# An attention and mixture-of-experts block on eight cores: feed-forward units of four tiles, permutation matrices from one matrix, and another order of loading

## The chip, the cores and the metric

One Trainium2 chip, eight cores, one launch. Each core works on half of the tokens of one sequence; the cores don't talk to each other. The metric is the device time in microseconds of the slowest core.

## The reference

Input x is [4, 1024, 128] in float32. One transformer layer is computed, all in float32:

```python
x = x + attn(layernorm(x), W_attn, W_proj)     # 16 heads of 8
x = x + ffn(layernorm(x), gate_w, e_bias, up_w, down_w, shared_up_w, shared_down_w)
```

The attention doesn't see single keys. Keys and values are sums over aligned blocks of 4, 8, ..., 1024 tokens that have ended, and over the tail of the token's own block of 4. The feed-forward part has 32 experts of 64 hidden units and a shared one of 256. A router (sigmoid, best 4 of 8 groups, best 6 experts, weights normalised and times 2.5) gives each token 32 weights, most of them zero. All experts are computed for all tokens:

```python
h = relu(x @ up.T) ** 2            # 32*64 + 256 = 2304 hidden units
h = h * weight_of_its_expert       # the shared expert has none
y = h @ down
```

## The kernel before

A core gets 1024 tokens of x in 8 tiles of 128, of which 4 (the even ones, `T0`, `WT`) are its own and 4 are there for the sums over blocks only. Layernorm statistics, root and scaling are made for pairs of tiles (`stats`, `var`, `rstd`, `apply`, p = 0 to 3). The task `xs` multiplies a pair by 0/1 matrices (`sel_own`, `tail_sel`, `sel_other`, `ident`, held in `CST`) and `xse` evacuates the result to XALL. Two halves (h = 0, 1; two pairs each) are then projected: `pj`, `high` and `low` (a split in two float32r parts, COMPk and COMPq), `rep` (the permutation matrices `PERM` copy rows to the places of the heads, and the rows of `ROWS` are added), `rows_act` and `rows_dve` (to KA, QA). Attention has a pass for maxima (`max`, `red`) and one for the sums (`exp`, `expa`, `pv`).

From the attention on, all is done in two windows: w = 0 is three tiles (384 tokens), w = 1 the fourth (128). Each has its second layernorm (`xcx` to `xle`), router (`logits` to `comb`, `cT`, `cTe`), and a feed-forward part. Its 18 chunks of 128 hidden units are taken in units (`UNITS`): for w = 0 nine units of 2 chunks, for w = 1 one of 2 and four of 4 chunks. The first unit is the shared expert. A unit is: `up` on TensorE, three matmuls a chunk (high and low parts of weights and of x); `relu` and `sqa` on ScalarE; `wb` on TensorE, one matmul a chunk that spreads the expert weights over the chunk's rows; the product `had` on VectorE; `dn`, the down-projection, one float32 matmul for each chunk and tile, summed in PSUM bank 7 (w = 0) or 6 (w = 1). `fin` adds the residual into Y and SyncE stores it.

The order of instructions on every engine is made by a planner at build time (`work`, `plan`): each task has an engine, an estimated duration and its needs, and the planner places them by longest remaining way plus a table of hand-given corrections (`BIAS`). It also gives out the PSUM banks: one or a pair (`BANKS`) of a ring, each freed by the task in `FREED_BY`. Where TensorE would be idle it plans `fill` matmuls on zeros (line 782), which keep its clock up; thirteen wide ones run at the start (line 775). An engine's queue is strictly in that order.

The constants come in two transfers on ScalarE's queue: `cst` (four 128x128 matrices and selection columns, bf16) and `places` ([128, 512], bf16). Each of four `perm` tasks on ScalarE writes one group's permutation matrices, 512 columns, as PLACES times a column of 0 and 1:

```python
ins = act.activation(PERM[:, g, :, :].rearrange("p a r -> p (a r)"), PLACES[:, :], ACT.Copy, scale=group_sel[:, g:g + 1])
```

SyncE's queue loads x in order x0 (tiles 0, 1), xb (tiles 4 to 7), wsm, up, down; ScalarE's loads x1 (tiles 2, 3), cst, places, rows, bias.

Of the kernel before, what the change touches and what calls it, by code (L numbers as in the profile page):

```python
# [33 lines left out]
WIN = (3 * P, P)  # L34

# [22 lines left out]
def hidden(w, u):  # L58

    return ("had" if u else "sqa", w, u)  # L60
# [7 lines left out]
LANDING = (("x0", 4.8), ("x1", 0.5), ("cst", 0.8), ("xb", 0.8), ("wsm", 0.8), ("places", 0.5), ("rows", 1.3), ("bias", 0.6), ("up", 4.5), ("down", 4.0))  # L68


def work():
# [12 lines left out]
    put(("cste", 0), "act", act(4 * P), ("ld", "cst"))  # L84
    put(("identr", 0), "act", 0.2, ("ld", "cst"))
    put(("ghigh", 0), "act", 0.12, ("ld", "wsm"))
    put(("glow", 0), "dve", 0.11, ("ghigh", 0))
    put(("wpc", 0), "dve", 0.69, ("ld", "wsm"))
    for g in range(NG):
        put(("perm", g), "act", 0.61, ("ld", "places"), ("ld", "cst"))  # L90
    for p in range(SUPER):
        put(("stats", p), "dve", 0.4, ("ld", ("x0", "x1", "xb", "xb")[p]))
# [3 lines left out]
        put(("xs", p), "pe", 0.83, ("apply", p), ("cste", 0))  # L96
        put(("xse", p), "act", act(3 * P), ("xs", p))
    for h in range(2):
# [6 lines left out]
        for r in range(2):  # L105
            for t in "kq":
                eng = EVAC[h][t]
                put(("rep", h, t, r), "pe", 0.68 if eng == "act" else 0.46, ("low", h, t), ("perm", 2 * r + 1), ("ld", "rows"))
# [8 lines left out]
    for w in range(NW):  # L117
        n = WIN[w]
        put(("xc", w), "pool", 0.13 + n * 1.7e-3, ("apply", T0[w] + WT[w] - 1), ("split", 0, 3))
        for g in range(NG):  # L120
# [9 lines left out]
            put(("split", w, g), "pool", 0.48, ("mfin", w, g), ("mT",) + divmod(m - 2, NG) if m >= 2 else None)  # L130
# [34 lines left out]
        put(("cTe", w), "act", act(n), ("cT", w))  # L165
# [3 lines left out]
        for u in range(NU[w]):  # L169
            cols = len(UNITS[w][u]) * n  # L170
            put(("up", w, u), "pe", 3 * len(UNITS[w][u]) * fast(n) + 0.04, ("xle", w), *[("wlow", k) for k in range(PIECES)])
            put(("relu", w, u), "act", act(cols), ("up", w, u))
            put(("sqa", w, u), "act", act(cols) + 0.025, ("relu", w, u))
            if u:
                put(("wb", w, u), "pe", len(UNITS[w][u]) * fast(n) + 0.03, ("cTe", w), ("sel", 0), ("sqa", w, u))
                put(("had", w, u), "dve", dve(cols), ("wb", w, u))
            put(("dn", w, u), "pe", len(UNITS[w][u]) * WT[w] * f32mm(P), hidden(w, u), ("ld", "down"), ("oevac", w, 1))
        put(("fin", w), "dve", 0.26 * WT[w], ("dn", w, NU[w] - 1), ("x1", w), ("r2", w))
        put(("yst", w), "sp", 2.3, ("fin", w))
        if w == 0:  # L180
            put(("sel", 0), "pool", 1.85, ("ld", "cst"), ("split", 0, 3))
# [6 lines left out]
BANKS = {"max": 2, "exp": 2}  # L188
BANKS.update({k: 1 for k in ("xs", "pj", "rep", "vch", "tkv", "tq", "mT", "oT", "aT", "xcx", "vs", "logits", "cT", "proj", "up", "wb")})
FREED_BY = {"max": ("red",), "exp": ("expa",), "xs": ("xse",), "vch": ("vev",), "tkv": ("tkve",), "tq": ("tlg",), "mT": ("madd",), "oT": ("ao",),  # L190
            "aT": ("aTe",), "xcx": ("xle",), "vs": ("v2",), "logits": ("sco",), "pj": ("low",), "cT": ("cTe",), "proj": ("x1",), "up": ("relu",),
            "wb": ("had",)}
# [6 lines left out]
def banks(name):  # L199

    return 2 if name[0] in ("up", "wb") and name[1] == 0 else BANKS.get(name[0], 0)


def freed_by(name):

    if name[0] == "rep":
# [4 lines left out]

SUMS = {("oT", 0, 1): (6, "new"), ("oT", 1, 1): (6, "new"), ("dn", 0, 0): (7, "adds"), ("dn", 0, NU[0] - 1): (7, "shut"),
        ("dn", 1, 0): (6, "adds"), ("dn", 1, NU[1] - 1): (6, "shut")}
# [11 lines left out]
ARRAY = {"max": 0.5, "exp": 0.5, "xs": 0.75, "logits": 0.12, "vs": 0.02, "oT": 0.33, "aT": 0.33, "mT": 0.33, "cT": 0.33, "pv": 0.82, "rep": 0.85, "xcp": 0.85}  # L225
NARROW = {"up": 0.5, "wb": 0.5}
# [963 lines left out]
```

## Time and profile before

| | us |
|---|---|
| time, median of 3 runs | 108.74 |
| lowest and highest | 108.33, 119.69 |
| the profiled execution | 109.01 |
| its span, slowest core (5) | 107.2 |
| its fastest core (4) | 103.2 |

Busy times on core 5: TensorE 100.6 us (94% of the span), VectorE 67.1, ScalarE 59.2, GpSimd 20.5. The matmuls' ends are modelled and overlap, so a busy TensorE isn't one at its peak; the distance between starts tells more. Of a group of instructions of one line only the first start is given, with the busy time of all. Transfers are shown on the queue that issues them (SPq is SyncE's, ACTq ScalarE's).

### The profile page before, as it was taken

Reading aid. Unit: us, or ns where it says so; the run is one execution under the profiler, and the core shown is the slowest. Engines: PE = TensorE matmul, PEld = TensorE weight load, DVE = VectorE, ACT = ScalarE, POOL = GpSimd, SP = SyncE. Lnnn points to the kernel's source line nnn. Section 1 sums busy time; section 2 is a strip of 40 time slices with the busy share of each in tenths; the row PEclk is TensorE's granted clock in tenths of the full one; section 3 lists DMA queues with packets and bytes.
Section 4 is the critical chain, followed back from the end, with each engine's and each line's share of the span. In section 5 each row is a group of like instructions: output and inputs, shape, how many; then the busy total and the mean of one; then the engine's idle time right before and its main releaser. Section 6 shows DMA issues by size and latency. Waiting matters only on the chain.

```text
span 107.2 us, 2662 instructions; the slowest of 8 cores (103.2 to 107.2 us)
## 1 busy us (share of the span) xinstructions
PE 100.6 (94%) x1012; PEld 81.6 (76%) x1012; DVE 67.1 (63%) x195; ACT 59.2 (55%) x103; POOL 20.5 (19%) x50
## 2 busy tenths in 40 slices
PE   5999199999999999989999999999999999999991
PEld 2369079978866555636587789999999999999990
DVE  5768022789999999599696343888814499700301
ACT  0530475545663657796888772687899996000000
POOL 6223200000063876914203011020000000000000
PEclk9999957999999999999999999999999999999999
DMA  2899960000000000000000000000000000000010
GB/s 86 145 310 309 322 241 0 6 3 0 0 0 6 0 0 6 0 3 0 6 0 9 0 0 6 0 0 3 0 6 0 0 0 0 6 0 0 0 73 24
DMA packets 1740, 4.21 MB, mean 39 GB/s; under 512 B 320, under 2 KB 1088, under 8 KB 1472
## 3 DMA queue, kind: packets, MB, share of 16 engines
q1 hardware_dynamic: 1008, 3.29, 9.3%
q10 hardware_dynamic: 720, 0.76, 3.4%
q8 instruction: 8, 0.13, 0.5%
q14 instruction: 4, 0.03, 0.1%
HBM read 3.79 MB, written 0.26 MB: 38 GB/s over the span
## 4 chain that ended last, share of the span: by engine, by line
PE 56%; DVE 5%; issue 2%; ACT 1%; DVEq 0%; ACTq 0%
PE ring L923 15%; PE ring L905 11%; PE ring L769 8%; PE ring L912 4%; PE ring L760 4%; PE ring L747 2%; PE ring L755 2%; PE ring L894 1%; ACT PT L676 1%; PE ring L844 1%; PE ring L863 1%; PE ring L743 1%; DVE MXR L1054 1%; PE ring L887 1%; DVE SCO L949 1%
## 5 line engine op out<-in xcount | busy, mean ns | idle before, releaser
L1054 DVE TENSOR_REDUCE MXR<-ring 128x2 f32<-128x256 f32 (+3 forms) x32 | 24.8, 818 | 2.5 <-PE ring L747 2.1
L676 ACT ACTIVATE PT<-ring 128x768 f32<-128x768 f32 (+1 forms) x24 | 20.5, 881 | 8.9 <-PE ring L760 8.5
L923 PE MATMUL ring<-WDN,HID 128*128 128x128 f32 x144 | 16.6, 275 | 0.0
L923 PEld LDWEIGHTS ring<-WDN,HID 128*128 128x128 f32 x144 | 16.4, 192 | 0.0
L1097 DVE TENSOR_TENSOR HID<-HID,ring 128x768 f32<-128x768 f32 (+1 forms) x12 | 9.6, 860 | 5.3 <-PE ring L912 5.3
L707 ACT ACTIVATE HID<-ring 128x768 f32<-128x768 f32 (+2 forms) x14 | 10.1, 719 | 2.3 <-PE ring L905 2.3
L905 PE MATMUL ring<-XH,WUH 128*128 128x384 f32 (+1 forms) x36 | 11.3, 314 | 0.0
L769 PE MATMUL ring<-PT,VA 128*32 128x128 f32 (+2 forms) x224 | 11.2, 323 | 0.0
L905 PE MATMUL ring<-XL,WUH 128*128 128x384 f32 (+1 forms) x36 | 11.0, 305 | 0.0
L905 PE MATMUL ring<-XH,WUL 128*128 128x384 f32 (+1 forms) x36 | 11.0, 305 | 0.0
L747 PE MATMUL ring<-KA,QA 30*128 30x128 f32 (+3 forms) x64 | 9.8, 379 | 0.0
L760 PE MATMUL ring<-QA,KA 32*128 32x128 f32 (+2 forms) x112 | 9.8, 300 | 0.0
L712 ACT ACTIVATE HID<-HID 128x768 f32<-128x768 f32 (+2 forms) x14 | 9.6, 743 | 0.0
L1105 DVE SCALAR_TENSOR_TENSOR Y<-ring,RVAR,X 128x128 f32<-128x128 f32 x4 | 1.2, 347 | 11.0 <-PE ring L923 11.0
L769 PEld LDWEIGHTS ring<-PT,VA 128*32 128x32 f32 x224 | 5.6, 109 | 3.0 <-issue 2.0
L602 POOL TENSOR_TENSOR MS<-MALL,zeros 128x12 fp32r<-128x12 f32 (+1 forms) x8 | 1.7, 210 | 30.5 <-DVE MALL L1061 30.5
L782 PE MATMUL ring<-zeros 128*128 128x256 bf16 x47 | 7.0, 279 | 0.0
L760 PEld LDWEIGHTS ring<-QA,KA 32*128 32x128 f32 x112 | 7.0, 190 | 0.0
L905 PEld LDWEIGHTS ring<-XH,WUH 128*128 128x128 f32 x36 | 6.8, 190 | 0.0
L905 PEld LDWEIGHTS ring<-XL,WUH 128*128 128x128 f32 x36 | 6.8, 190 | 0.0
L905 PEld LDWEIGHTS ring<-XH,WUL 128*128 128x128 f32 x36 | 6.8, 190 | 0.0
L775 PE MATMUL ring<-zeros 128*128 128x512 bf16 x13 | 5.7, 632 | 1.1 <-POOL zeros L562 1.1
(140 smaller groups left out, 177.1 us busy)
## 6 DMA issues: line engine op xcount, KB each, us to landing
HID<-in_up SPq DMA_DIRECT2D x1, 1152.0 KB, 11.3
WDN<-in_down SPq DMA_DIRECT2D x1, 1152.0 KB, 13.9
ROWS<-in_rows ACTq DMA_DIRECT2D x1, 320.0 KB, 14.0
WSM<-in_wsm SPq DMA_DIRECT2D x1, 272.0 KB, 6.4
X<-in_x SPq DMA_DIRECT2D x1, 256.0 KB, 5.7
out<-Y SPq DMA_DIRECT2D x1, 192.0 KB, 1.9
CSTB<-in_cst ACTq DMA_DIRECT2D x1, 146.0 KB, 5.8
X<-in_x ACTq DMA_DIRECT2D x1, 128.0 KB, 2.7
```

Of the source, the lines that this page charges most:

```text
L676: ins = act.activation(PT[:, m % NPT, 2 * (j % 2):2 * (j % 2) + 2, 0:cols], pair("exp", *k)[:, :, 0:cols], ACT.Exp, scale=SCALE)
L707: ins = act.activation(dst, src, ACT.Relu)
L712: ins = act.activation(hid(w, u), hid(w, u), ACT.Square)
L747: ins = pe.matmul(bank[:, b, at:at + cols], QA[Q * e:Q * e + R_MAX, g, P * i:P * i + P], KA[Q * e:Q * e + R_MAX, g, 0:cols], start=False, ...
L760: ins = pe.matmul(bank[:, b, at:at + nt], KA[Q * e:Q * e + Q, g, P * c:P * c + P], QA[Q * e:Q * e + Q, g, q0:q0 + nt], start=False, stop=T ...
L769: ins = pe.matmul(opsum[Q * e:Q * e + Q, t0:t0 + nt], VA[:, v0:v0 + Q], PT[:, PT_INDEX[w, g, n] % NPT, e, at:at + nt], start=(c == 0 and s ...
L775: pe.matmul(opsum, zeros_b[:, 0:P], zeros_b[:, :], start=True, stop=True)
L782: pe.matmul(ring[:, bank, 0:2 * P], zeros_b[:, 0:P], zeros_b[:, 0:2 * P], start=(state == "new"), stop=(state == "new"), skip_group_check= ...
L905: ins = pe.matmul(chunk_bank("up", w, u, n), wa[:, P * j:P * j + P], xa[:, window(w)], start=(m == 0), stop=(m == 2), skip_group_check=True)
L923: ins = pe.matmul(dsum[w][:, P * i:P * i + P], hid(w, u)[:, h0:h0 + P], WDN[:, j, :], start=(u == 0 and n == 0 and i == 0), stop=(u == NU[ ...
L1054: ins = dve.reduce_max(MXR[:, i, pair_heads(j)], pair("max", *k)[:, :, at:at + cols], AX.X)
L1097: ins = dve.tensor_tensor(dst, dst, weights, ALU.mult)
```

## The change

1. Feed-forward units. The first three units (`EARLY`) stay as they were: `up`, `wb` and so on for 384 tokens, and their own tasks for the fourth tile (`upn`, `relun`, `sqan`, `wbn`, `hadn`), the shared unit alone and units 1 and 2 together. Units 3 to 8 are made for all 512 tokens at once. They wait for the second layernorm and the router of both windows and take two full banks. The down-projections of the fourth tile get tasks of their own (`dnn`), which read the wide units. HID becomes one tensor [chunk, token]; the up weights land in its first part.
2. Permutation matrices. PERM is cleared by a memset on GpSimd, and six ScalarE copies of 128 columns write one matrix of places into its parts (`SPREAD`). The memsets of MS and CT leave the head of GpSimd's queue and become planned tasks (`msz`, `ctz`).
3. Loading. `csta` (sel_own, tail_sel, places) comes second on SyncE's queue, `cstb` (sel_other, identity, expert columns) second on ScalarE's; the second half of x comes as x2 behind csta and x3 behind cstb. PLACES is no transfer of its own. The copy of the 0/1 matrices to float32 is shared by ScalarE (`cste`, 256 columns) and VectorE (`cstd`, 256), and `xs` waits for both.
4. The planner's landing times, ready times and BIAS table are new, so the order of work differs throughout.

```diff
+EARLY = 3
+UNITS = ((NCH - 2, NCH - 1),) + tuple((2 * u, 2 * u + 1) for u in range(NCH // 2 - 1))
+NARROW_UNITS = (UNITS[0], sum(UNITS[1:EARLY], ()))
+NU = len(UNITS)
+NARROW_SUMS = NARROW_UNITS + UNITS[EARLY:]
+def unit_cols(u):
+    return WIN[0] if u < EARLY else TOKENS
+SPREAD = ((0, 0), (0, 2), (1, 1), (2, 0), (2, 1), (3, 2))
...
-    put(("cste", 0), "act", act(4 * P), ("ld", "cst"))
+    put(("cste", 0), "act", 0.35, ("ld", "ca"))
+    put(("cstd", 0), "dve", 0.34, ("ld", "cb"))
-    for g in range(NG):
-        put(("perm", g), "act", 0.61, ("ld", "places"), ("ld", "cst"))
+    for n in range(len(SPREAD)):
+        put(("perm", n), "act", 0.22, ("ld", "ca"))
+    put(("msz", 0), "pool", 0.75)
+    put(("ctz", 0), "pool", 0.55)
...
+    for u in range(NU):
+        n, k = unit_cols(u), stage(u)
+        cols, ready = 2 * n, [0] if u < EARLY else [0, 1]
+        put(("up", k, u), "pe", 6 * fast(n) + 0.04, *[("xle", w) for w in ready], *xl)
+        put(("relu", k, u), "act", act(cols), ("up", k, u))
+        put(("sqa", k, u), "act", act(cols) + 0.025, ("relu", k, u))
+        if u:
+            put(("wb", k, u), "pe", 2 * fast(n) + 0.03, *[("cTe", w) for w in ready], ("sel", 0), ("sqa", k, u))
+            put(("had", k, u), "dve", dve(cols), ("wb", k, u))
+        put(("dn", 0, u), "pe", 2 * WT[0] * f32mm(P), hidden(u), ("ld", "down"), ("oevac", 0, 1))
...
             sp.dma_start(X[:, 0:2, :], a["x"][:, 0:2, :]).then_inc(s_ld["x0"], 16)
-            sp.dma_start(X[:, 4:, :], a["x"][:, 4:, :]).then_inc(s_ld["xb"], 16)
+            sp.dma_start(CSTA[:, :], a["csta"]).then_inc(s_ld["ca"], 16)
+            sp.dma_start(X[:, 4:6, :], a["x"][:, 4:6, :]).then_inc(s_ld["x2"], 16)
             sp.dma_start(WSM[:, :], a["wsm"]).then_inc(s_ld["wsm"], 16)
...
-            pool.memset(MS[:, :, :, :].bitcast(f32), 0.0).then_inc(s_init, 1)
-            pool.memset(CT[:, :].bitcast(f32), 0.0).then_inc(s_init, 1)
+            pool.memset(PERM[:, :, :, :].bitcast(f32), 0.0).then_inc(s_perm, 1)
...
-            act.dma_start(CSTB[:, :], a["cst"]).then_inc(s_ld["cst"], 16)
-            act.dma_start(PLACES[:, :], a["places"]).then_inc(s_ld["places"], 16)
+            act.dma_start(CSTB[:, :], a["cstb"]).then_inc(s_ld["cb"], 16)
+            act.dma_start(X[:, 6:, :], a["x"][:, 6:, :]).then_inc(s_ld["x3"], 16)
             act.dma_start(ROWS[:, :], a["rows"]).then_inc(s_ld["rows"], 16)
...
-                    ins = act.activation(PERM[:, g, :, :].rearrange("p a r -> p (a r)"), PLACES[:, :], ACT.Copy, scale=group_sel[:, g:g + 1])
+                    part, block = SPREAD[k[0]]
+                    act.wait_ge(s_ld["ca"], 16)
+                    act.wait_ge(s_perm, 1)
+                    ins = copy(PERM[:, :, part, :].rearrange("p g (e r) -> p g e r", r=Q)[:, :, :, HS * block:HS * block + HS], places)
...
                     wait_done("cste", 0)
+                    wait_done("cstd", 0)
...
+                elif kind == "cstd":
+                    dve.wait_ge(s_ld["cb"], 16)
+                    ins = dve.tensor_copy(CST[:, 2 * P:], CSTB[:, 0:2 * P])
```

## Rows read from the trace of the kernel before

**Rows 1.** Cores: us from first to last instruction, mean granted TensorE clock.
```profile
core 5: 107.2 us, clock 0.984
...
core 7: 103.7 us, clock 0.984
```

**Rows 2.** Chain that ended last, core 5: start us, us, engine, line.
```profile
71.43 5.32 PE ring L905 x30
...
91.41 13.46 PE ring L923 x120
```

**Rows 3.** Table of stretches, core 5: length, busy by engine, PEclk, DMA share, GB/s.
```profile
92.00:105.00 13.00, 12.86 (x116) 12.66 (x114) 2.03 (x6) 0.00 (x0) 0.00 (x0) 1.00 0.04 15
```

**Rows 4.** Time line of core 5, first 23 us: start us, busy us, engine, line.
```profile
1.14 0.74 POOL L567 MEMSET MS<- 128x768 f32 x1
...
9.43 0.27 PE L794 MATMUL ring<-CST,XN 128*128 128x128 f32 x1
...
12.08 0.72 ACT L642 ACTIVATE PERM<-PLACES,CSTB 128x512 fp32r<-128x512 bf16 x1 [3.82 <-DMA PLACES<-in_places]
...
22.15 0.38 ACT L625 ACTIVATE COMPk<-ring 128x256 fp32r<-128x256 f32 x1 [0.30 <-PE ring L802]
```

**Rows 5.** Time line of core 7, first 18 us, ScalarE.
```profile
7.05 0.31 ACT L625 ACTIVATE identr<-CSTB 128x128 fp32r<-128x128 bf16 x1 [2.45 <-DMA CSTB<-in_cst]
...
7.27 0.61 ACT L625 ACTIVATE CST<-CSTB 128x512 f32<-128x512 bf16 x1
...
8.11 0.72 ACT L642 ACTIVATE PERM<-PLACES,CSTB 128x512 fp32r<-128x512 bf16 x1
...
10.18 1.94 ACT L642 ACTIVATE PERM<-PLACES,CSTB 128x512 fp32r<-128x512 bf16 x3
...
17.21 0.38 ACT L625 ACTIVATE COMPk<-ring 128x256 fp32r<-128x256 f32 x1 [0.30 <-PE ring L802]
```

**Rows 6.** Transfers of core 5: queue, count, KB, us from issue to landing.
```profile
HID<-in_up SPq DMA_DIRECT2D x1, 1152.0 KB, 11.3
...
ROWS<-in_rows ACTq DMA_DIRECT2D x1, 320.0 KB, 14.0
...
PLACES<-in_places ACTq DMA_DIRECT2D x1, 128.0 KB, 10.3
```

**Rows 7.** Transfers of core 7, the same columns.
```profile
PLACES<-in_places ACTq DMA_DIRECT2D x1, 128.0 KB, 6.4
```

**Rows 8.** Table of stretches of core 5, columns as in rows 3.
```profile
10.20:13.60 3.40, 0.94 (x9) 0.60 (x7) 0.26 (x4) 1.52 (x4) 0.70 (x1) 1.00 0.94 312
13.60:17.00 3.40, 3.34 (x12) 3.02 (x13) 0.67 (x3) 1.78 (x3) 0.00 (x0) 0.53 0.50 172
```

**Rows 9.** Table of stretches of core 7.
```profile
44.20:50.00 5.80, 5.56 (x81) 2.98 (x81) 3.38 (x8) 3.63 (x6) 1.27 (x6) 0.82 0.01 3
```

**Rows 10.** Time line of core 5, up matmuls of 384 (26 apart) and 128 columns (20).
```profile
71.90 0.34 PE L905 MATMUL ring<-XH,WUH 128*128 128x384 f32 x1
...
76.42 0.33 PE L905 MATMUL ring<-XH,WUL 128*128 128x384 f32 x1
...
78.98 0.27 PE L905 MATMUL ring<-XH,WUH 128*128 128x128 f32 x1
...
81.21 0.28 PE L905 MATMUL ring<-XH,WUL 128*128 128x128 f32 x1
```

**Rows 11.** Time line of core 5, fourth tile's layernorm and weights, three tiles' output.
```profile
65.44 0.28 ACT L625 ACTIVATE OS<-ring 128x128 f32<-128x128 f32 x1 [1.66 <-PE ring L769]
...
70.57 0.28 DVE L1085 TENSOR_TENSOR XL<-ring,XH 128x128 fp32r<-128x128 f32 x1
...
78.89 0.27 ACT L625 ACTIVATE CT<-ring 64x128 fp32r<-64x128 f32 x1
...
100.88 0.87 DVE L1105 SCALAR_TENSOR_TENSOR Y<-ring,RVAR,X 128x128 f32<-128x128 f32 x3 [7.82 <-PE ring L923]
```

**Rows 12.** Page, costliest groups: busy us, mean ns of one, idle before, releaser.
```profile
L1097 DVE TENSOR_TENSOR HID<-HID,ring 128x768 f32<-128x768 f32 (+1 forms) x12 | 9.6, 860 | 5.3 <-PE ring L912 5.3
```

More of the change, by code:

```diff
@@ L168, in work @@
         put(("r2", w), "dve", 0.08, ("v2", w))
[L169 to L179, printed above, removed]
         if w == 0:
-            put(("sel", 0), "pool", 1.85, ("ld", "cst"), ("split", 0, 3))
+            put(("sel", 0), "pool", 1.85, ("ld", "cb"), ("split", 0, 3))
             for k in range(PIECES):
@@ new lines, in work @@
+    for v, chunks in enumerate(NARROW_SUMS):
+        cols = len(chunks) * P
+        if v < len(NARROW_UNITS):
+            put(("upn", 1, v), "pe", 3 * len(chunks) * fast(P) + 0.04, ("xle", 1), *xl)
+            put(("relun", 1, v), "act", act(cols), ("upn", 1, v))
+            put(("sqan", 1, v), "act", act(cols) + 0.025, ("relun", 1, v))
+            if v:
+                put(("wbn", 1, v), "pe", len(chunks) * fast(P) + 0.03, ("cTe", 1), ("sel", 0), ("sqan", 1, v))
+                put(("hadn", 1, v), "dve", dve(cols), ("wbn", 1, v))
+        put(("dnn", 1, v), "pe", len(chunks) * f32mm(P), narrow_hidden(v), ("ld", "down"), ("oevac", 1, 1))
@@ L199, in banks @@
 def banks(name):
-    return 2 if name[0] in ("up", "wb") and name[1] == 0 else BANKS.get(name[0], 0)
+    return BANKS.get(name[0], 0)
 def freed_by(name):
@@ L266 @@
+    ('xs', 0): -45.5, ('xs', 1): 78.1, ('xs', 2): -69.6, ('xse', 0): -63.5, ('xse', 1): -1.6, ('xse', 2): -53.6, ('yst', 0): 107.8,
+    ('yst', 1): 62.4,
 }
@@ L504, in build @@
         CT = sb("CT", [P, BANK], f32r)
-        HID = [sb(f"HID{w}", [P, NCH * WIN[w]]) for w in range(NW)]
-        WUP = HID[1]
+        HID = sb("HID", [P, NCH * TOKENS])
+        WUP = HID[:, 0:NCH * P]
+        HIDT = HID[:, :].rearrange("p (c t) -> p c t", t=TOKENS)
         Y = sb("Y", [P, SUPER, C])
@@ L908, in _ @@
                     _, u = k
-                    wait_done("cTe", w)
                     wait_done("sel", 0)
-                    for n, j in enumerate(UNITS[w][u]):
-                        ins = pe.matmul(chunk_bank("wb", w, u, n), SEL[:, P * j:P * j + P], CT[:, window(w)], start=True, stop=True)
+                    if kind == "wb":
+                        wait_done("cTe", 0)
+                    if kind == "wbn" or u >= EARLY:
+                        wait_done("cTe", 1)
+                    tokens = window(1) if kind == "wbn" else slice(0, unit_cols(u))
@@ L913, in _ @@
+                    bank = narrow_bank("wbn", u)[0] if kind == "wbn" else wide_bank("wb", u)[0]
+                    for n, j in enumerate((NARROW_UNITS if kind == "wbn" else UNITS)[u]):
+                        ins = pe.matmul(bank[:, n, :], SEL[:, P * j:P * j + P], CT[:, tokens], start=True, stop=True)
                 else:
                     _, u = k
-                    wait_done(*hidden(w, u))
+                    chunks, units = (UNITS[u], NU) if kind == "dn" else (NARROW_SUMS[u], len(NARROW_SUMS))
@@ L917, in _ @@
+                    wait_done(*(hidden(u) if kind == "dn" else narrow_hidden(u)))
                     if u == 0:
```

226 lines of the change are left out of this document (127 added, 99 removed).

## The prediction

> **What bounds the kernel now.** I read the spans of the eight cores first, because the time is that of the slowest. Core 5 (and core 1 with it) needs 107.2 us, core 7 103.7 us, and all run the same program [rows 1]. The profiled execution took 109.01 us, so 1.8 us lie outside the span of 107.2; the median of the runs shown is 108.74, 0.3 lower. My sum is made against 109.01, and its result needs no shift larger than that 0.3.
>
> Next I read the chain that ended last. From 71.4 to 104.9 us it is TensorE and nothing else: up-projection matmuls, broadcast matmuls of the expert weights, then 13.46 us of nothing but down-projection records, then the last 128 columns of output [rows 2]. The table by stretches says the same from the other side: from 92 to 105 us TensorE is busy 12.86 of 13.00 while ScalarE has nothing left and VectorE 2.0 us [rows 3]. So in the feed-forward part every nanosecond taken from TensorE comes off the end, and the other engines have some 13 us in hand.
>
> Then I asked why core 5 is slower than core 7, with the time lines of the first 23 us. On core 5 TensorE ends the matmuls of the first x tile pair at 9.7 us, but ScalarE can't evacuate them: the first permutation matrix (L642) stands ahead in its queue and waits 3.82 us for PLACES, until 12.08 [rows 4]. On core 7 PLACES has landed when ScalarE asks, the same instruction runs at 8.11, and nothing is held up [rows 5]. The list of transfers gives the reason: PLACES takes 10.3 us from issue to landing on core 5 and 6.4 on core 7; ROWS, behind it in ScalarE's queue, takes 14.0 and in_up, a transfer of SyncE's queue, 11.3 [rows 6, 7]. The wait is paid twice. TensorE has only 0.94 us of work between 10.2 and 13.6, and the granted clock of the following stretch is 0.53 [rows 8]: 1.2 instead of 2.4 GHz for most of it. The first evacuation of the second half (COMPk) starts at 22.15 on core 5 and at 17.21 on core 7 [rows 4, 5], 4.9 us apart. From there core 5 needs 107.2 - 22.15 = 85.05 us to its end. Core 7 needs 86.5; it has a stretch at 0.82 near 47 us that core 5 hasn't [rows 8, 9]. So the second part is as good as rigid, 85.05 us, and one loss of clock costs 1.5 us.
>
> **The change, part by part.**
>
> *Feed-forward units.* 18 chunks of 128 hidden units each have 3 up matmuls, and 16 of them one broadcast matmul, over 384 columns (three tiles) and again over 128 (the fourth tile). Units past the third hold 12 chunks; for them 12 x 4 = 48 pairs of 384 and 128 columns become 48 matmuls of 512. Durations in the trace overlap, so I take the distance of starts. 384 columns: (76.42 - 71.90) / 26 = 173.8 ns. 128 columns: (81.21 - 78.98) / 20 = 111.5 ns [rows 10]. At 2.4 GHz, 384 columns are 160 ns, so 13.8 are fixed, and 512 columns should take 213.3 + 13.8 = 227 ns. A pair is 285.3, the gain 58 ns, times 48 = 2.8 us. Bounds from the same rows: a line through 128 and 384 gives 173.8 + 128 x (62.3 / 256) = 205 ns, and a gain of 3.9 us; pure proportion gives 4/3 x 173.8 = 232, and 2.6. I take 2.8, since the narrow ones sit on a floor and the wide ones don't.
>
> The rows say that a matmul of 128 columns is no cheaper than 111.5 ns [rows 10]. The Trainium skill (TensorE: Matmul & The Clock Gate, "Back-to-back issue gap") has for the isolated case a gap of N/2.4 + 2.5 ns. By that, 128 columns cost 56 ns and 384 and 512 cost 162 and 216, so the merge would save 2 ns a pair and, as an estimate from that page, 0.1 us in all. The trace doesn't follow it here: each of these matmuls brings a new stationary matrix, and 111.5 was measured. What the rule would make of the time is the rival "no gain in the units" below.
>
> The down-projection stays at 72 fp32 matmuls, recorded as 144 of about 112 ns (13.46 / 120) [rows 2]. ScalarE and VectorE handle the same columns in fewer instructions. Their cover is the 13 us above; if it were gone, TensorE would wait for them.
>
> What is late next: six of nine units can start only when the fourth tile is normalised. Its chain runs from 65.44 to about 70.85 [rows 11], and TensorE fills it today with up matmuls of the first three tiles. After the change only 3 units x 6 = 18 of these are left (3.1 us), the sums of the shared unit (12 records, 1.3 us) and nine narrow router matmuls of the first window at the floor of 111.5 ns (1.0 us): 5.4 us against 5.4. I take 0; at worst the sums aren't ready and 1.3 us are idle. After 70.85 the remaining up matmuls are 36 x 0.227 + 18 x 0.1115 = 10.2 us, until about 81; the weights of the fourth tile were copied for TensorE at 78.89 in the run of before [rows 11], so the broadcasts have no wait.
>
> *The end.* Today the three tiles' result is written at 100.88 in 0.87 us, with 4 us of TensorE's work still ahead [rows 2, 11], and only one tile, 0.3 us by the same row, follows the last matmul. Now both sums need the last wide unit, so three tiles can follow it. I add 0.5 us.
>
> *Permutation matrices and constants.* ScalarE loses four scaled copies of 512 columns (1.94 for three of them [rows 5], so 2.6 us) and gets six copies of 128 columns. A copy of 128 columns (identr) holds the queue 0.22 us, 7.05 to 7.27 [rows 5], so six are 1.3 and strided writes might make 1.8: a gain of 1.3. Its copy of constants halves, 0.2 less. VectorE gets the other half, about 0.3, at a time when it waits for x anyway; it waits for cstb, and behind it in its queue are later x tiles, which land no earlier. GpSimd's memset of PERM has 2048 columns against 768 in 0.74 us [rows 4]: 2.0 us, from 1.14 to 3.1, done long before the first matrix. The two memsets that left the head of its queue (0.74 for MS) run later between inverse roots; if one is in the way, an x tile is late by 0.7 at most.
>
> *Transfers.* PLACES is gone; its data stands in csta, second in SyncE's queue. So the 3.82 us wait and the lost clock, 4.9 us on the slowest core, have no place left. In front of csta and cstb are 256 KB of x instead of up to 512; at the 312 GB/s of [rows 8] that is up to 0.8 us earlier for the matmuls of the first x tiles. x itself comes in four pieces, the second half about as late as the constants were. SyncE issues one transfer more, 0.4 us for what follows; in_up and in_down have slack. On core 7 the start thus shortens by 0.7 + 0.2 + 1.3 = 2.2 us. Bounds: 0.7 if ScalarE's time was hidden, 3.7 if the order of the work also closes the gaps that the planner left while it waited for PLACES.
>
> *Sum.* 107.2 - 4.9 = 102.3; -2.2 = 100.1; -2.8 = 97.3; +0.5 = 97.8; +1.5 for one loss of clock on the slowest core, as core 7 has it (it moves with each core's phase, and one of eight is likely to have it) = 99.3; +1.8 outside the span = 101.1. I say 101.0.
>
> **The rivals.**
>
> *The third transfer of ScalarE's queue is late again.* PLACES was third there; now x tile pair 3 is. If it lands at 12.0, as PLACES did, its chain (statistics, root, matmuls, evacuation) starts some 4 us after the 8 us at which the forecast has it, but it blocks the second half's work alone, and that of the first half runs meanwhile. I put half of the 4.9 back: 103.5. For it: the place in the queue. Against it: what ran beside PLACES was in_wsm and in_up, with 2 and 9 KB a row; beside x pair 3 runs x pair 2, with 1 KB. On that the Trainium skill (DMA: Bandwidth & Descriptors, "Queues, rings and completion order") says that each DMA engine goes round robin between queues, packet by packet. That agrees with PLACES being held while in_up was moving, and speaks against this rival, and for ROWS (2.5 KB a row) landing with in_wsm. If ROWS keeps its 14.0 us, the replication waits until 16 us, and the time is the same 103.5.
>
> *No gain in the units.* TensorE streams as before or waits 2.8 us for the fourth tile: 103.8.
>
> *Only the units gain.* The wait moves to another transfer as long: 109.0 - 2.8 + 0.5 = 106.7.
>
> *Slower.* The wide units run in series: a product of 768 columns is 860 ns [rows 12], 1.15 for 1024. With relu and square at the same price a unit leaves 3.4 us between its up matmuls and its sums; 16 records x 112 ns = 1.8 of them are filled by the sums of the unit before, 1.65 aren't. Six times that is 9.9, and the time 111. It decides from 1.6 us idle per unit. For it: a wide unit takes two full banks twice. Against it: three pairs of banks, the work of both windows ready at once, and ScalarE's 13 us in hand.
>
> **How the numbers follow.** Forecast 0.74 (its own range 98.5 to 103.0: start term 0.7 to 3.7, with or without the loss of clock). Late third transfer 0.12, at 103.5. No gain in the units 0.06, at 103.8, of which the rule of the isolated gap has 0.02. Only the units 0.04, at 106.7, which is 1.9% faster. Slower 0.04, at 111. The range is 98.5 to 104.2: it takes in the first three but for their edges. About 2% of the time, 2.2 us, can be told from no change; so faster 0.92, same 0.04, slower 0.04.
>
> **What the next profile would show.** Right: spans of the cores within 2 us; no ScalarE wait on a transfer after 8 us; COMPk of the second half at 14 to 16.5 us on all; 36 + 12 matmuls of 512 columns 227 ns apart; TensorE full from the first up matmul to the end; some 31 us there instead of 33.5. Wrong: a gap or a granted clock under 1 between 65 and 80 us, a wait of VectorE for x, of TensorE for ROWS, or starts 250 ns apart.

## The result and the profile after

| | before | after |
|---|---|---|
| median of 4 runs, us | 108.53 | 105.04 |
| lowest and highest | 108.04, 119.69 | 104.67, 110.87 |
| profiled execution, and span of its slowest core | 109.01, 107.2 | 104.89, 103.1 |

The ratio of the times is 0.968, with a 95% interval of 0.962 to 0.975: 3.2% faster. The forecast was 101.0 with a range of 98.5 to 104.2, so the gain is under half of what was forecast, and the time is outside the range. Most kernels here have some slow executions, mostly with a core at a low granted clock (the 110.87 above: core 3 at 0.906, 109.1 us), and the ratios, here and below, leave them out. 1.8 us lie outside the span again (104.89 - 103.1), so the missing time is inside it.

The cores of after, to be read against [rows 1]:

```profile
core 2: 99.8 us, clock 1.000
core 3: 103.1 us, clock 0.983
...
core 6: 102.6 us, clock 0.983
core 7: 102.1 us, clock 0.983
```

Five cores need 99.8 to 100.3 us, three need 102.1 to 103.1, and these three have lost clock. The prediction expected the spans within 2 us of each other; the spread was 4.0 us before (103.2 to 107.2) and is still 3.3.

To find the place I cut each span in two at the first maximum that VectorE takes for the attention (MXR): behind it the order of work is the same on every core. Before, on cores 7 and 5 (time lines of VectorE):

```profile
18.46 1.01 DVE L1054 TENSOR_REDUCE MXR<-ring 128x2 f32<-128x256 f32 x2
```

```profile
23.40 1.01 DVE L1054 TENSOR_REDUCE MXR<-ring 128x2 f32<-128x256 f32 x2
```

and after, on core 3:

```profile
21.87 1.94 DVE L1129 TENSOR_REDUCE MXR<-ring 128x2 f32<-128x256 f32 x4
```

From there to the end core 5 of before needs 107.2 - 23.40 = 83.8 us, core 3 of after 103.1 - 21.87 = 81.2. The same subtraction gives 81.2 to 81.3 on all eight cores of after: the second part gained 2.6 us. The first part gained 23.40 - 21.87 = 1.5 us on the slowest core, where 7.1 were forecast (4.9 + 2.2), and nothing on the best one: core 7 had 18.46 before, core 2 has 18.54 now.

**The second part.** The chain that ended last, core 3:

```profile
69.93 8.39 PE ring L972 x36
...
88.62 12.12 PE ring L995 x108
100.74 0.03 issue
100.77 0.35 DVE Y L1187
```

From 69.93, where the chain enters the wide units (their first up matmul starts at 69.78), to the last sum (100.74) TensorE has no gap, 30.8 us; before it was 71.43 to 104.87, 33.4 [rows 2]. The first wide unit starts 48.06 us behind MXR (69.93 - 21.87), where the stretch of before began 48.03 behind it (71.43 - 23.40), so nothing in between waits for the fourth tile. The time line of TensorE gives the pace of the up matmuls with 512 columns:

```profile
69.78 0.50 PE L972 MATMUL ring<-XH,WUH 128*128 128x512 f32 x1
...
75.20 0.39 PE L972 MATMUL ring<-XH,WUL 128*128 128x512 f32 x1
...
77.92 0.40 PE L972 MATMUL ring<-XH,WUL 128*128 128x512 f32 x1
```

There are 35 distances from 69.78 to 77.92, 233 ns each; the last 12, from 75.20, are 227 ns. In VectorE's time line the three tiles' output runs at 96.75, with 4 us of TensorE's work still to come, as before [rows 11]:

```profile
96.75 0.87 DVE L1187 SCALAR_TENSOR_TENSOR Y<-ring,RVAR,X 128x128 f32<-128x128 f32 x3 [6.02 <-PE ring L995]
```

**The first part.** ScalarE's time line of core 3, to be read against [rows 4, 5]:

```profile
5.59 1.29 ACT L674 ACTIVATE PERM<-CSTA 128x128 fp32r<-128x128 bf16 x6
6.79 0.29 ACT L674 ACTIVATE identr<-CSTB 128x128 fp32r<-128x128 bf16 x1
11.02 0.23 ACT L694 ACTIVATE WGB<-WSM 128x32 fp32r<-128x32 f32 x1 [3.94 <-DMA WSM<-in_wsm]
11.15 0.85 ACT L674 ACTIVATE XALL<-ring 128x384 f32<-128x384 f32 x2
...
20.63 0.39 ACT L674 ACTIVATE COMPk<-ring 128x256 fp32r<-128x256 f32 x1 [0.30 <-PE ring L864]
```

The permutation matrices are written by 6.9 us in 1.29 us for six, as forecast. But the wait in front of the first evacuation (XALL) is still there: 3.94 us, until 11.02. It stands on another instruction, WGB (task `ghigh`, the rounded half of the gate weights, which TensorE doesn't read before the router's matmuls at 65.8 us), and on another transfer, in_wsm. On core 5 of before the wait was 3.82 us, until 12.08 [rows 4]. WGB stood ahead of the first evacuation before the change too, between CST and PERM of [rows 5], as on core 7:

```profile
7.89 0.23 ACT L645 ACTIVATE WGB<-WSM 128x32 fp32r<-128x32 f32 x1
```

TensorE's time line of core 3 shows the consequence, and VectorE has a wait of 1.78 us for the same transfer (wmean, which also stands ahead of the variances of the second half of x):

```profile
8.93 0.82 PE L843 MATMUL ring<-zeros 128*128 128x256 bf16 x6
12.10 0.68 PE L898 MATMUL ring<-WSM,XALL 128*128 128x128 f32 x4 [2.36 <-ACT XALL L674]
```

```profile
11.02 0.29 DVE L1094 TENSOR_REDUCE wmean<-WSM 128x1 f32<-128x128 f32 x1 [1.78 <-DMA WSM<-in_wsm]
```

The table of stretches of core 3 (columns as in [rows 3]), to be read against [rows 8]:

```profile
6.00:8.00 2.00, 2.00 (x17) 1.62 (x16) 0.84 (x4) 1.08 (x6) 0.28 (x1) 1.00 0.86 202
8.00:10.20 2.20, 1.75 (x16) 1.41 (x15) 0.87 (x4) 0.00 (x0) 0.00 (x0) 1.00 1.02 311
10.20:13.60 3.40, 1.50 (x8) 1.32 (x9) 2.10 (x13) 0.99 (x3) 1.25 (x2) 0.91 1.00 311
13.60:17.00 3.40, 3.40 (x15) 2.96 (x14) 2.29 (x7) 1.36 (x3) 0.12 (x1) 0.59 0.64 250
```

TensorE idles 2.36 us and is then granted 0.59 of its clock from 13.6 to 17.0 us. From the first projection (12.10) to MXR core 3 needs 9.8 us; the cores that kept their clock need 8.15 (core 2: 10.39 to 18.54). In that stretch TensorE has no gap, and before it was no different: core 7 needed 18.46 - 10.38 = 8.1 us,

```profile
10.38 1.10 PE L829 MATMUL ring<-WSM,XALL 128*128 128x256 f32 x4
```

with three copies of 512 columns on ScalarE in it [rows 5]. So, as the work is ordered here, the moment of the first projection and the clock decide the first part, and what ScalarE saves behind that moment is worth nothing.

The transfers of core 3:

```profile
ROWS<-in_rows ACTq DMA_DIRECT2D x1, 320.0 KB, 9.9
WSM<-in_wsm SPq DMA_DIRECT2D x1, 272.0 KB, 8.9
```

and of core 5 of before:

```profile
WSM<-in_wsm SPq DMA_DIRECT2D x1, 272.0 KB, 6.4
```

Over the eight cores WSM takes 7.2 to 8.9 us from issue, 7.8 in the mean, where it took 6.2 to 7.8 before, 7.0 in the mean. ROWS takes 7.3 to 11.4, where it took 11.2 to 14.3. ROWS moved forward, WSM back, and the core has a use for WSM at 8 us and for ROWS not before 14.

### The profile page after: what moved, and what is told of

Same layout as the page of the kernel before. It is cut to its first block, busy times and chain, and to the rows that moved or that the text cites. A ratio compares the mean times of both kernels' runs of the same rounds, so it can differ in the third digit from the quotient of the medians.

```text
span 103.1 us, 2553 instructions; the slowest of 8 cores (99.8 to 103.1 us)
## 1 busy us (share of the span) xinstructions
PE 96.9 (94%) x955; PEld 75.8 (73%) x955; DVE 66.9 (65%) x193; ACT 56.6 (55%) x99; POOL 22.4 (22%) x51
## 4 chain that ended last, share of the span: by engine, by line
PE 59%; ACT 2%; DVE 1%; issue 1%; ACTq 0%
PE ring L995 16%; PE ring L972 13%; PE ring L830 9%; PE ring L821 4%; PE ring L983 4%; ACT PT L725 2%; PE ring L816 2%; PE ring L808 2%; PE ring L906 1%; PE ring L956 1%; PE ring L925 1%; PE ring L938 1%; PE ring L804 1%; PE ring L934 1%; PE ring L949 1%
## 5 line engine op out<-in xcount | busy, mean ns | idle before, releaser
L830 PE MATMUL ring<-PT,VA 128*32 128x128 f32 (+2 forms) x224 | 11.2, 323 | 0.0
L1171 DVE TENSOR_TENSOR HID<-HID,ring 128x1024 f32<-128x1024 f32 (+1 forms) x8 | 8.7, 1147 | 2.6 <-PE ring L983 2.6
L972 PE MATMUL ring<-XH,WUH 128*128 128x512 f32 (+2 forms) x24 | 8.8, 367 | 0.0
L757 ACT ACTIVATE HID<-ring 128x1024 f32<-128x1024 f32 (+1 forms) x9 | 8.4, 952 | 0.5 <-PE ring L972 0.4
L762 ACT ACTIVATE HID<-HID 128x1024 f32<-128x1024 f32 (+1 forms) x9 | 8.5, 980 | 0.0
L972 PE MATMUL ring<-XH,WUL 128*128 128x512 f32 (+2 forms) x24 | 8.4, 350 | 0.0
L972 PE MATMUL ring<-XL,WUH 128*128 128x512 f32 (+2 forms) x24 | 8.4, 349 | 0.0
L640 POOL TENSOR_TENSOR WUL<-HID,WUH 128x384 fp32r<-128x384 f32 x6 | 6.0, 1013 | 0.0
L843 PE MATMUL ring<-zeros 128*128 128x256 bf16 x38 | 5.9, 275 | 0.0
L816 PE MATMUL ring<-ROWS 32*128 32x128 bf16 (+1 forms) x48 | 5.4, 242 | 0.1
L816 PEld LDWEIGHTS ring<-ROWS 32*128 32x128 bf16 x48 | 2.2, 91 | 4.1 <-ACT PT L725 1.6
## 6 DMA issues: line engine op xcount, KB each, us to landing
HID<-in_up SPq DMA_DIRECT2D x1, 1152.0 KB, 12.1
```

The costliest lines, as they stand in the source:

```text
L640: ins = pool.tensor_tensor(WUL[:, cols], WUP[:, cols], WUH[:, cols].bitcast(f32), ALU.subtract)
L757: ins = act.activation(dst, src, ACT.Relu)
L762: ins = act.activation(units, units, ACT.Square)
L816: pe.matmul(spaced(bank, b, own_at, P), KS[Q * e:Q * e + Q, :], repeated(QS[Q * e:Q * e + Q, :], len(own_at)), start=True, stop=False, ski ...
L830: ins = pe.matmul(opsum[Q * e:Q * e + Q, t0:t0 + nt], VA[:, v0:v0 + Q], PT[:, PT_INDEX[w, g, n] % NPT, e, at:at + nt], start=(c == 0 and s ...
L972: ins = pe.matmul(bank[:, n, :], wa[:, P * j:P * j + P], xa[:, tokens], start=(m == 0), stop=(m == 2), skip_group_check=True)
```

## Experiments

All kernels are variants of the one before (names with b) or after (names with a). Times are medians of four executions if not said otherwise, and ratios are to executions of the kernel before on the same chip; "first projection" and "MXR" are the starts of these instructions on each core.

**1. The gain of the units, undone alone (a_split_columns).**

```diff
+                        for part in [slice(0, WIN[0]), window(1)] if kind == "up" and u >= EARLY else [tokens]:
+                            out = bank[:, n, part] if kind == "up" and u >= EARLY else bank[:, n, :]
...
+                                ins = pe.matmul(out, wa[:, P * j:P * j + P], xa[:, part], start=(m == 0), stop=(m == 2), skip_group_check=True)
...
+                        for part in [slice(0, WIN[0]), window(1)] if kind == "wb" and u >= EARLY else [tokens]:
```

> The changed kernel with one edit: each of the 48 matmuls of 512 columns is issued as one of 384 and one of 128 columns, in the same place of the order. Theory A (a matmul of 128 columns is held at a floor of about 111 ns): 48 times 58 ns, 2.8 us more, all of it at the end of the span, so 107.8 us and a ratio to before of 0.99 to 1.0. Theory B (only streamed columns count, and what the units gained came from their order): within 0.3 us of the changed kernel, 105 us.

Measured: 108.19 to 122.46, and in every execution some cores lost clock, in the one of 122.46 down to 0.791, so the times decide nothing. I read the four cores of the profile that kept it. Core 0 has MXR at 18.93 and a span of 102.8: 83.9 us behind MXR, where after has 81.2 and before 83.8; cores 1, 4 and 6 have 84.0. TensorE's time line shows the old pace:

```profile
67.99 0.34 PE L974 MATMUL ring<-XL,WUH 128*128 128x384 f32 x1
68.16 0.34 PE L974 MATMUL ring<-XH,WUL 128*128 128x384 f32 x1
68.34 0.23 PE L974 MATMUL ring<-XH,WUH 128*128 128x128 f32 x1
68.40 0.28 PE L974 MATMUL ring<-XL,WUH 128*128 128x128 f32 x1
68.51 0.27 PE L974 MATMUL ring<-XH,WUL 128*128 128x128 f32 x1
68.62 0.40 PE L974 MATMUL ring<-XH,WUH 128*128 128x384 f32 x1
```

It follows that the whole gain behind MXR is in the width of these 48 matmuls: everything else of the new units is in this kernel, and it is back at the 83.8 of before.

**2. The permutation copies of before, moved behind (b_perm_later).** All four stand on ScalarE behind the third evacuation.

```diff
+_act = [n for n in ORDER["act"] if n[0] != "perm"]
+_at = _act.index(("xse", 2)) + 1
+ORDER["act"] = _act[:_at] + [("perm", g) for g in range(NG)] + _act[_at:]
```

> The kernel before with one edit: ScalarE's four permutation copies, which wait for PLACES, stand behind the third evacuation of x instead of ahead of the first. Theory A (the loss of the slow cores is paid because a waiting instruction stands ahead of work that is ready): on the slow cores the first evacuation starts near 9.8 us instead of 12.7, the first maxima near 19.5 instead of 23.4, the granted clock stays near 1 before 20 us; 105 to 106 us, ratio to before 0.97 to 0.98. Theory B (the start is bound by the arrival of the data, wherever the wait stands): first maxima unchanged within 0.5 us, ratio 0.995 to 1.005.

Measured: 108.79 (108.63 to 108.96), no gain. The kernel before had a median of 108.96 on this chip, but its two fastest executions took 106.36 and 106.53, and against these the edit is 2.3 us slower. XALL now starts at 9.0 to 10.4 on all cores and the first projection at 10.4 to 11.8, yet MXR at 20.7 to 23.4. ScalarE of core 7:

```profile
10.18 0.49 ACT L628 ACTIVATE XALL<-ring 128x384 f32<-128x384 f32 x1 [0.26 <-PE ring L797]
...
13.86 2.55 ACT L645 ACTIVATE PERM<-PLACES,CSTB 128x512 fp32r<-128x512 bf16 x4
16.30 0.37 ACT L628 ACTIVATE COMPk<-ring 128x256 fp32r<-128x256 f32 x1
```

The wait is gone: on core 1, where PLACES took 10.4 us as on the slow cores of before, the first evacuation starts at 9.59 and the first projection at 10.96 (12.69 and 13.64 on core 1 of before). But 2.55 us of copies in a row now hold up COMPk. The edit traded one block for another, so it does not tell the price of the wait; number 3 moves less.

**3. Only the waiting copy moved (b_perm0_behind).** One task, `("perm", 0)`, goes from ahead of the first evacuation to behind the second.

```diff
+_act.remove(("perm", 0))
+_act.insert(_act.index(("xse", 1)) + 1, ("perm", 0))
```

> The kernel before with the one permutation copy that stands ahead of the first evacuation moved behind the second, nothing else. Theory A (place in the queue): on a core where PLACES lands at 12, first evacuation at 9.7 instead of 12.7, first projection near 11 instead of 13.7, first maxima at 20.5 to 21.5 instead of 23.4. Theory B (arrival): the maxima don't move, as the third evacuation waits in its place.

Measured: 105.67 and 107.02 in two executions beside 107.73 for the kernel before; the ratio is 0.993 (0.979 to 1.008), which can't be told from 1. The profiled one has spans of 102.7 to 103.9, all at full clock, where the profiled one of before had 103.2 to 107.2 [rows 1]. ScalarE of core 7, the slowest:

```profile
9.16 0.23 ACT L648 ACTIVATE WGB<-WSM 128x32 fp32r<-128x32 f32 x1
10.38 0.49 ACT L628 ACTIVATE XALL<-ring 128x384 f32<-128x384 f32 x1 [0.99 <-PE ring L797]
11.15 0.49 ACT L628 ACTIVATE XALL<-ring 128x384 f32<-128x384 f32 x1 [0.29 <-PE ring L797]
11.54 2.55 ACT L645 ACTIVATE PERM<-PLACES,CSTB 128x512 fp32r<-128x512 bf16 x4
```

No core has MXR later than 20.09 (23.40 before). But PLACES took 7.0 to 9.1 us here and on no core the 10.3 of before, so the case that the edit is for didn't occur. My account of before (the wait for PLACES and the clock lost to it) fits its profile, but the times don't establish it: in the second execution four cores were at clock 0.98. In this kernel WGB waits for in_wsm too, but here the transfer lands at 8.0 to 9.2 us and is hidden.

**4. The instruction that waits now, moved (a_ghigh_later, a_ghigh_fixed).** `ghigh` goes behind the first evacuations of KA on ScalarE, and on VectorE `wpc` (wmean) and `glow` move back too. In a_ghigh_later the two stand behind `low`, in a_ghigh_fixed further back, behind the first QA:

```diff
+move("act", ("ghigh", 0), ("rows_act", 0, "k", 1))
+move("dve", ("wpc", 0), ("rows_dve", 0, "q", 1))     # a_ghigh_later: ("low", 0, "q")
+move("dve", ("glow", 0), ("wpc", 0))
```

> The changed kernel with three tasks that wait for the small weights (in_wsm) moved back: the router weights' copy on ScalarE behind the first rows, its remainder and the centring of the projection on VectorE behind the first low parts. Theory A (they hold the evacuations of x and the statistics of its second half, which are ready): first evacuation near 8.3 us instead of 9.5 to 11.2, first projection at the landing of in_wsm, 1.1 us earlier on every core, first maxima 17.6 to 20.5 instead of 18.7 to 21.9; 1 us less, 104 us. Theory B (the projections need in_wsm anyway and nothing else was late): within 0.3 us of the changed kernel.

Measured: 104.72 and 105.97 (two others 110.86 and 111.18), no gain. XALL starts at 7.8 to 8.6, but `glow` needs `ghigh`, and that now runs late; VectorE of core 5:

```profile
16.05 0.19 DVE L1101 SCALAR_TENSOR_TENSOR WGB<-WSM,WGB 128x32 fp32r<-128x32 f32 x1 [2.29 <-ACT WGB L705]
```

This is a wait that my edit made, behind which QA is late.

> The changed kernel with the three tasks that wait for in_wsm moved back, this time with VectorE's two behind its own rows (after rows_dve of the first half), so that nothing waits for ScalarE's copy in turn. Theory A (the wait is only in the wrong place of two queues): first projection at the landing of in_wsm, first maxima 8.15 us after it, as on every core of the changed kernel with a full clock; 1.0 to 1.1 us less in the span of cores that keep the clock, none of it lost before 18 us; about 104 us. Theory B (the second half of x is what comes last): the distance from the projection to the maxima grows by what the projection gains, and the spans stay as in the changed kernel.

Measured, with that wait gone: 102.0, 102.9, 104.58 and 109.14, median 103.74, ratio 0.957 (0.945 to 0.968), made with the two lowest. In the profiled execution (104.58) MXR is at 18.1 to 18.7 on seven cores and at 20.30 on core 4, whose TensorE shows what is left:

```profile
11.74 0.68 PE L909 MATMUL ring<-WSM,XALL 128*128 128x128 f32 x4 [2.13 <-DMA WSM<-in_wsm]
```

The first projection multiplies by WSM. Where that transfer is late (9.5 us from issue on this core), no order of instructions brings it forward. From first projection to MXR every core needs 8.6 us here (18.14 - 9.59 on core 0), where 8.15 was expected: the moved tasks now run on VectorE just ahead of the first maximum, and cost 0.4 us there (core 0, MXR at 18.14):

```profile
16.68 0.28 DVE L1105 TENSOR_REDUCE wmean<-WSM 128x1 f32<-128x128 f32 x1
```

**5. The second half of x ahead of the projections (a_xs_first).** On top of a_ghigh_later, and thus with its wait on VectorE, to give TensorE work while WSM is awaited (the fill matmuls there go, and the waits for PSUM banks are adapted):

```diff
+for _n in (2, 3):
+    move("pe", ("xs", _n), ("xs", _n - 1))
+    move("act", ("xse", _n), ("xse", _n - 1))
```

> As the one before, and TensorE also makes the matmuls of the second half of x and ScalarE evacuates them while in_wsm is awaited; the six fill matmuls there are gone. Theory A (TensorE is full from the first projection to the first maxima, 7.3 us, and idle before it): its work behind the landing of in_wsm is 1.7 us shorter, first maxima another 1 to 1.7 us earlier on the late cores, no core loses clock before 20 us; 102 to 103 us, ratio to before 0.94 to 0.955. Theory B (the second half of x arrives too late to be used there): no better than the one before, or slower by the time that TensorE waits for it.

Measured: 105.84, and 107.81 to 108.52 in the other three; MXR at 21.3 to 24.1 in the profiled execution (108.52). The second half of x isn't ready either; TensorE of core 3:

```profile
10.56 0.46 PE L872 MATMUL ring<-CST,XN 128*128 128x128 f32 x2 [1.47 <-DVE XN L1103]
...
12.19 0.61 PE L917 MATMUL ring<-WSM,XALL 128*128 128x128 f32 x4
```

The idle time moves, and the first projection comes at 12.19 instead of at 9.9 in a_ghigh_later. This way of filling the wait for WSM loses; what it would do without the wait of a_ghigh_later wasn't tried.

**6. Why WSM is late: size of the pieces (a_x_whole).** The second half of x as one transfer of SyncE's queue, as before the change (VectorE waits for it with both pairs); ROWS is thus third in ScalarE's queue.

```diff
-            sp.dma_start(X[:, 4:6, :], a["x"][:, 4:6, :]).then_inc(s_ld["x2"], 16)
+            sp.dma_start(X[:, 4:, :], a["x"][:, 4:, :]).then_inc(s_ld["x2"], 16)
-            act.dma_start(X[:, 6:, :], a["x"][:, 6:, :]).then_inc(s_ld["x3"], 16)
```

> The changed kernel with the second half of x in one transfer of 256 KB (2 KB a row) behind csta on SyncE's queue, as before, instead of two of 128 KB (1 KB a row); ROWS moves up in ScalarE's queue. Theory A (rows of 1 KB and less load at 200 to 260 GB/s between 6 and 8 us where rows of 2 KB load at 310 to 340): in_wsm lands 0.4 to 0.8 us earlier than in the changed kernel, 8.8 to 10 us, first maxima the same amount earlier. Theory B (only the bytes ahead of it count): in_wsm lands where it did or later, since ROWS now moves beside it for longer.

Measured: 103.81 and 105.67 in two executions. In the profile, of the second, MXR is at 18.5 to 22.9. Core 0:

```profile
ROWS<-in_rows ACTq DMA_DIRECT2D x1, 320.0 KB, 8.0
WSM<-in_wsm SPq DMA_DIRECT2D x1, 272.0 KB, 9.7
```

Larger pieces of x don't bring WSM forward: it takes 7.1 to 9.7 us instead of 7.2 to 8.9, and the rate from 6 to 8 us is no higher than on the cores of after (222 and 243 GB/s on cores 0 and 3, where after has 231 and 202). ROWS takes 6.4 to 8.0 us instead of 7.3 to 11.4. The edit also puts 128 KB more of x ahead of WSM in its own queue, so it speaks, by the rates, against the size of x's pieces as the cause (the small `csta` and `cstb` stayed) but can't say how much ROWS alone takes from WSM; number 7 can.

**7. ROWS behind WSM (a_fixed_rows, a_rows_behind), and after once more (a_again).** SyncE issues ROWS behind in_wsm. a_fixed_rows has this on top of a_ghigh_fixed; a_rows_behind has it alone, with every instruction of after in its place.

```diff
             sp.dma_start(WSM[:, :], a["wsm"]).then_inc(s_ld["wsm"], 16)
+            sp.dma_start(ROWS[:, :], a["rows"]).then_inc(s_ld["rows"], 16)
             sp.dma_start(WUP[:, :], a["up"]).then_inc(s_ld["up"], 16)
...
-            act.dma_start(ROWS[:, :], a["rows"]).then_inc(s_ld["rows"], 16)
```

> As the one before, and ROWS is issued on SyncE's queue behind in_wsm instead of on ScalarE's beside it. Theory A (in_wsm is late because 320 KB of ROWS move beside its 272): in_wsm lands 0.7 to 1.0 us earlier, near 8.6, and the first maxima with it; 103 us, ratio to before 0.95. Theory B (in_wsm is late because the small pieces ahead of it move slowly): within 0.3 us of the one before, or slower if ROWS is then awaited near 13 us.

> The kernel after the change with one edit: the transfer of ROWS is issued by SyncE behind in_wsm instead of by ScalarE behind x tile pair 3; the order of all tasks is as it was, so ScalarE's copy of the high gate weights (WGB) still stands ahead of the first evacuation. It separates the two edits of a_fixed_rows (101.26, ratio 0.945) and a_ghigh_fixed (103.74, 0.957). Theory A (WSM is late because ROWS moves beside it in the other queue; the waiting instruction is the place where that hurts): WSM takes 6 to 8 us from issue instead of 7.2 to 8.9, so WGB runs at 8.2 to 10.2, the first projection at 9.5 to 11, the first maximum at 17.6 to 19.2 on all cores, the rest stays 81.2; time 101.5 to 103, ratio 0.945 to 0.96. Theory B (the place in the queue is all that counts and WSM lands as before): WGB at 9.6 to 11 as in the run of after, slowest first maximum near 21.5, time 104 to 105.

> The kernel after the change, unchanged, on the same chip as a_rows_behind, so that the two are compared without a difference between chips. If the first result is representative: 104 to 105.5, ratio 0.962 to 0.975, first maximum at 18.5 to 22 us by core, rest 81.2; if the chip matters for the landing times, the slowest core's first maximum may differ by 1 us either way, with the rest at 81.2 again.

| | executions compared, us | ratio to before | first projection | MXR | behind MXR |
|---|---|---|---|---|---|
| after, first result | 104.67 to 105.19 | 0.968 (0.962 to 0.975) | 10.4 to 12.1 | 18.5 to 21.9 | 81.2 |
| a_again | 104.78, 105.44 | 0.973 (0.957 to 0.988) | 10.4 to 12.2 | 18.6 to 21.9 | 81.2 |
| a_ghigh_fixed | 102.0, 102.9 | 0.957 (0.945 to 0.968) | 9.6 to 11.7 | 18.1 to 20.3 | 81.2 |
| a_rows_behind | 101.52 to 102.64 | 0.941 (0.932 to 0.951) | 9.7 to 10.5 | 17.9 to 18.7 | 80.9 |
| a_fixed_rows | 101.02 to 101.38 | 0.945 (0.940 to 0.951) | 9.0 to 10.3 | 17.5 to 18.8 | 80.8 |

The three columns on the right are of the profiled execution of each (a_again 109.56, a_ghigh_fixed 104.58). The last column is of cores that lost no clock behind MXR. Core 5 of a_rows_behind, its latest at the start:

```profile
9.44 0.23 ACT L694 ACTIVATE WGB<-WSM 128x32 fp32r<-128x32 f32 x1 [2.87 <-DMA WSM<-in_wsm]
9.58 0.85 ACT L674 ACTIVATE XALL<-ring 128x384 f32<-128x384 f32 x2
```

```profile
10.53 0.68 PE L898 MATMUL ring<-WSM,XALL 128*128 128x128 f32 x4 [0.50 <-ACT XALL L674]
```

```profile
ROWS<-in_rows SPq DMA_DIRECT2D x1, 320.0 KB, 7.8
WSM<-in_wsm SPq DMA_DIRECT2D x1, 272.0 KB, 7.3
```

WGB still stands in its bad place and still waits 2.87 us, but WSM takes 6.3 to 7.3 us from issue instead of 7.2 to 8.9. In the mean of the eight cores that is 6.8 instead of 7.8, and both means come again, in a_fixed_rows (5.7 to 8.0, mean 6.8) and in a_again (7.2 to 9.0, mean 7.8). TensorE waits 0.50 us here and at most 0.96 (core 1) instead of up to 2.36. No core loses clock before MXR, which is 3.2 us earlier on the slowest (18.69 against 21.87). ROWS isn't needed at once and lands in time. a_again, on the same chip, gives the first result again. So both the transfer beside WSM (ratio 0.941 with it behind) and the place of the waiting instructions (0.957 with them moved) cost time. The intervals just overlap, so the times don't say by themselves which costs more. The profiles say what each does: the first brings WSM 1.0 us forward; the second takes out the 1.1 us between WGB and the first projection (11.02 and 12.10 on core 3 of after) and gives 0.4 back on VectorE. With both mended one can't tell more than from the first alone: a_fixed_rows and a_rows_behind were measured on different chips, and their intervals overlap. Both beat both kernels: on its own chip every execution of theirs is under the fastest of before (106.69, 106.08), and a_rows_behind is also under a_again. In a_fixed_rows the evacuations are through before WSM is there, and TensorE of core 0 waits for the transfer itself:

```profile
10.27 0.68 PE L909 MATMUL ring<-WSM,XALL 128*128 128x128 f32 x4 [0.58 <-DMA WSM<-in_wsm]
```

## Why the prediction was wrong, point by point

**Transfers, "have no place left": the step that failed.** The text took 4.9 us off because PLACES and its wait were gone. The wait belonged to the place in ScalarE's queue ahead of the first evacuation as much as to the transfer. WGB, which needs in_wsm, stood in that place too (7.89 us on core 7 of before, a line that [rows 5] left out), and on six of the eight cores of before it waited for in_wsm, by 0.26 to 1.43 us. It was the next wait there. WGB starts 0 to 2.2 us later than before, by core (9.41 on core 4 in both; 8.84 and 11.02 on core 3). Some 0.45 us of it is one more transfer to issue ahead of in_wsm. The rest I put down to ROWS, which had 402 KB ahead of it in ScalarE's queue (128 + 146 + 128) and now has 336 (128 + 80 + 128). That this is what differs from before isn't shown: the cores of after had also moved less by 8 us, 1.10 to 1.45 MB against 1.26 to 1.54, and the two with the latest WSM (cores 3 and 6) had moved the least. Shown is that ROWS beside WSM costs 3.2 us: putting it behind gives them back (number 7), 1.6 in the first projection and 1.6 in the clock, although the cores of a_rows_behind had moved no more by 8 us (1.03 to 1.25 MB). The text looked at "the third transfer of ScalarE's queue" and at in_up beside PLACES; it never asked when in_wsm lands, which all projections need. And 4.9 us was the loss in one profiled execution: of 21 later executions of before, on three chips, five took 106.08 to 106.69, with no core's span over 104.9, so the loss that the term takes away isn't there every time.

The rival that names this outcome had 4 in 100: "the wait moves to another transfer as long", 106.7. It is what happened to the wait, 3.94 us against 3.82; the profiled time came out 1.8 lower (104.89), because the slowest MXR came 1.5 us earlier (that wait ended at 11.02 instead of 12.08) and the 0.5 us at the end, below, aren't there, while the units gave 0.2 less than forecast. One look at what the instructions ahead of the first evacuation still wait for would have given it the greater weight.

The Trainium skill (DMA: Bandwidth & Descriptors, "Queues, rings and completion order") says that a DMA engine goes round robin between the queues, packet by packet. The runs agree with it: with ROWS in the same queue behind it, WSM takes 6.3 to 7.3 us instead of 7.2 to 8.9. The text cited this rule for ROWS and didn't turn it round to ask what ROWS does to WSM.

**Start, 2.2 us: wrong.** Its parts were there (six copies in 1.29 us; the first x tiles multiplied from 7.37 us on core 3, where core 7 of before had 7.93). But 8.1 us of TensorE at full clock lie between first projection and MXR, before and after, so ScalarE's copies behind that point were hidden, and what lies ahead of it was hidden by the wait for WSM. COMPk of the second half was forecast at 14 to 16.5 us and ran at 20.63 on core 3. The bound "0.7 if ScalarE's time was hidden" was in the text; the measured value for the best core is 0 (18.46 and 18.54), outside it. In a_fixed_rows the best core has 17.54, 0.9 earlier.

**One loss of clock, 1.5 us: the size was right, the place wrong.** It was added for a loss near 47 us. It came between 10 and 17 us on cores 3, 6 and 7 and cost 9.8 - 8.15 = 1.6, the same loss that the first step had declared gone.

**Units, 2.8 us: right.** 2.6 measured behind MXR, and 2.7 when undone (83.9 - 81.2). The pace was forecast at 227 ns and is 227 in the last 12 distances, 233 over all. By the isolated gap of the Trainium skill (TensorE: Matmul & The Clock Gate, "Back-to-back issue gap") the gain would be 0.1 us in all, the estimate that the prediction worked out from it; the traces don't agree with that, as splitting the matmuls costs 2.7.

**The end, 0.5 us: not there.** The three tiles' sums still end 4 us ahead of the last matmul, since `dn` of the fourth tile comes last in the order.

**Fourth tile, 0: right.** TensorE is busy 23.96 of the 24 us from 66 to 90, and 48.06 against 48.03 us from MXR.

The forecast MXR of the slowest core was 23.40 - 4.9 - 2.2 = 16.3, and 21.87 was measured, 5.6 later. The rest was 83.8 - 2.8 + 0.5 + 1.5 = 83.0, and 81.2 was measured, 1.8 less. Together that is the 3.8 us between 99.3 and 103.1.

## What to carry to other kernels

When a wait is taken away at a place in a queue, list every other transfer that the instructions at that place still need, with its landing time on the slowest core, and price the latest of them as the new wait. A transfer that is moved forward can take its share from the one beside it in the other queue: order transfers over both queues by when they are needed, and put a large one that is needed late behind the one that is needed first. And before a saving on one engine is counted, look for a stretch behind it in which another engine has no gap.

## What the runs showed of the hardware

- A wait at the start can be paid twice. After 2.36 us of idle time TensorE was granted 0.59 of its clock from 13.6 to 17 us (core 3 of after); after 0.44 us (core 2) and, until MXR, on all cores of a_rows_behind (at most 0.96 us) it kept 2.4 GHz. So a first projection 1.6 us earlier on the slowest core (12.10 to 10.53) brought MXR forward by 3.2. It isn't the length of the wait alone: before its first projection core 3 of before waited 3.00 us and kept its clock, core 5 waited 2.52 and lost it.
- With the same order of transfers a transfer's time differs by core: WSM 7.2 to 8.9 us, ROWS 7.3 to 11.4. From 4 to 8 us the rates were low on core 3 of after, 202 GB/s from 6 to 8, and 311 from 8 on. The same stretch had 336 GB/s on core 5 of before. a_x_whole speaks against the size of x's pieces as the reason (222 and 243 GB/s from 6 to 8); what it is stays open.
- A float32r matmul with a new 128x128 stationary matrix follows the one before by 111.5, 174 and 227 ns for 128, 384 and 512 columns: 384 and 512 lie near their columns at 2.4 GHz plus 14 ns, 128 doesn't.
